# Linear attention: chunk states laid out as block-diagonal squares, and the masked products grouped

## The diff under test

The states of a group are also kept as three 128x128 squares (`state_sq`), zero outside the four 32x32 blocks on the diagonal. They are zeroed once at the start by GpSimd. For each group VectorE copies blocks 0 and 1, and ScalarE blocks 2 and 3. TensorE multiplies with whole squares in one stage `inter` after all masked products, in place of four small matmuls per chunk behind each chunk's masked product. In the list of the loop `k_turned` now stands ahead of `gated`, so ScalarE scales k before it squares the gated output. In the passage all four masked products stand together ahead of gate and energies, and `state` ahead of `norm_factors`.

```diff
@@ -167,6 +167,8 @@
             ldp = s1("ldp", [P, G])
             nw_p = s1("nw_p", [P, K])
 
+            state_sq = s1("state_sq", [P, C - 1, P])
+
             wq_raw = wdn[:, 4:12, :].rearrange("p f d -> p (f d)").bitcast(F32).rearrange("p (k d) -> p k d", k=K)
             wk_raw = (wgu[:, 0, 1:4, :].rearrange("p k f -> p (k f)").bitcast(F32)[:, 0:K * D]
                       .rearrange("p (k d) -> p k d", k=K))
@@ -205,6 +207,7 @@
             qd_ready = sem("qd_ready")
             sc_ps, probs_done, pv_done, og_done = sem("sc_ps"), sem("probs_done"), sem("pv_done"), sem("og_done")
             state_step, ogt_ready, sq_ready = sem("state_step"), sem("ogt_ready"), sem("sq_ready")
+            square_zero, square_done, square_half = sem("square_zero"), sem("square_done"), sem("square_half")
             ss_summed, ss_done, rs_ready = sem("ss_summed"), sem("ss_done"), sem("rs_ready")
             ogt_scaled, bc_done = sem("ogt_scaled"), sem("bc_done")
             oth_done, ot_done, wo_ps, y_done = sem("oth_done"), sem("ot_done"), sem("wo_ps"), sem("y_done")
@@ -275,6 +278,9 @@
                     if g in (1, 3):
                         st.append(("prep", b, (2, 5)[g // 2]))
                     st.append(("k",) + later)
+                    x_step = g == G - 2 and nb is not None
+                    if not x_step:
+                        st.append(("square", b, g))
                     if g >= 1:
                         st.append(("turned_back", b, g - 1))
                     for c in range(C):
@@ -282,10 +288,12 @@
                             st.append(("x", nb, c))
                         st.append(("values", b, g, c))
                         if c == 1:
+                            if x_step:
+                                st.append(("square", b, g))
                             st.append(("gate", b, g))
                         if c == 1 and g >= 1:
                             st.append(("ot", b, g - 1))
-                    st += [("gated", b, g), ("k_turned",) + later, ("norm_factors", b, g), ("prep", b, (1, 3, 4, 6)[g])]
+                    st += [("inter", b, g), ("k_turned",) + later, ("gated", b, g), ("norm_factors", b, g), ("prep", b, (1, 3, 4, 6)[g])]
                 return st
 
             def outputs_and_values(b, nb):
@@ -315,10 +323,11 @@
                 ctx = st.index(("values", b, g - 1, 1))
                 return [("X", "first loads")] + st[:weights] + [("X", "weights")] + st[weights:loads] + [
                     ("X", "loads")] + st[loads:ctx] + [("X", "ctx")] + st[ctx:] + [
-                    ("scores", b, g), ("probs", b, g), ("norm_factors", b, g - 1), ("X", "qk_hi"), ("state", b, g), ("X", "qk_lo"),
-                    ("prep", b, 4), ("values", b, g, 0), ("values", b, g, 1), ("gate", b, g), ("X", "en", 0, 1),
+                    ("scores", b, g), ("probs", b, g), ("X", "qk_hi"), ("state", b, g), ("norm_factors", b, g - 1), ("X", "qk_lo"),
+                    ("prep", b, 4), ("values", b, g, 0), ("values", b, g, 1), ("values", b, g, 2), ("values", b, g, 3), ("gate", b, g),
+                    ("square", b, g), ("X", "en", 0, 1),
                     ("turned_back", b, g - 1), ("ot_hi", b, g - 1), ("X", "soft", 0, 1), ("ot_lo", b, g - 1),
-                    ("X", "x1t", 0, 1), ("values", b, g, 2), ("values", b, g, 3), ("gated", b, g), ("X", "squares", 0),
+                    ("X", "x1t", 0, 1), ("inter", b, g), ("gated", b, g), ("X", "squares", 0),
                     ("X", "x1t_lo", 0, 1), ("X", "en", 2, 3), ("norm_factors", b, g), ("prep", b, 5), ("out_part", b, 0),
                     ("X", "x1t", 2, 3), ("out_part", b, 1), ("X", "soft", 2, 3), ("X", "x1t_lo", 2, 3),
                     ("X", "at", 0, 1), ("X", "at", 2, 3), ("out_part", b, 2), ("X", "xm_ps", 0), ("X", "squares", 1),
@@ -1304,6 +1313,7 @@
                         pool.sem_inc(prep_done, 1)
                         nc.gpsimd.memset(neg_half[:], -0.5)
                         nc.gpsimd.memset(eps_tile[:], EPS)
+                        nc.gpsimd.memset(state_sq[:], 0.0).then_inc(square_zero, 1)
                     elif part == 4:
 
                         for h in range(H):
@@ -1384,6 +1394,7 @@
                 def set_up(part):
                     if part == 0:
 
+                        act.sem_inc(square_done, 1)
                         act.dma_start(ldb[:], ld.rearrange("(a h) -> a h", a=1).to_broadcast([P, H])
                                       ).then_inc(ldb_loaded, 16)
                         for w, dst, src in (("wq", wq_raw, wq), ("wk", wk_raw, wk)):
@@ -1453,6 +1464,16 @@
                             mm = nc.scalar.activation(kn[:, :, r], turned[:, :, r], ACT.Identity,
                                                       scale=kdec_t[:, h:h + 1])
                         mm.then_inc(b5_done, 1)
+                    elif name == "square":
+                        g = a[0]
+                        if isinstance(b, int) and b == 0 and g == 0:
+                            act.wait_ge(square_zero, 1)
+                        act.wait_ge(b5_done, b5_read(b, b5_use("state", g)))
+                        act.wait_ge(og_done, 1 + b * G + g)
+                        for j in (2, 3):
+                            r = slice(j * HD, (j + 1) * HD)
+                            mm = nc.scalar.activation(state_sq[r, :, r], state[r, :, :], ACT.Copy)
+                        mm.then_inc(square_done, 1)
                     elif name == "gate":
                         act.wait_ge(b5_ps, b5_result(b, b5_use("gate", a[0])))
                         act.wait_ge(og_done, b * G + a[0] + 1)
@@ -1478,20 +1499,21 @@
                     if c == 0:
                         pe.wait_ge(og_done, 1 + b * G + g)
                         pe.wait_ge(probs_done, 1 + J * (b * G + g + 1))
-                    if c == 1:
-                        pe.wait_ge(qd_ready, b * G + g + 1)
-                        pe.wait_ge(b5_done, b5_read(b, b5_use("state", g)))
                     span = slice(c * P, (c + 1) * P)
                     for j in range(J):
                         cols = slice((g * J + j) * HD, (g * J + j + 1) * HD)
                         mm = nc.tensor.matmul(bank[4][j * HD:(j + 1) * HD, span], v[:, c, cols], probs[:, c, j, :],
                                               start=(c == 0), stop=(c == 0), skip_group_check=True)
-                    if c >= 1:
-                        for j in range(J):
-                            r = slice(j * HD, (j + 1) * HD)
-                            mm = nc.tensor.matmul(bank[4][r, span], state[r, c - 1, :], qd[r, g % 2, c - 1, :],
-                                                  start=False, stop=True, skip_group_check=True)
-                    mm.then_inc(pv_done, 1)
+                    if c == 0:
+                        mm.then_inc(pv_done, 1)
+
+                def inter(b, g):
+                    pe.wait_ge(qd_ready, b * G + g + 1)
+                    pe.wait_ge(square_done, 1 + b * G + g + 1)
+                    pe.wait_ge(square_half, b * G + g + 1)
+                    for c in range(1, C):
+                        nc.tensor.matmul(bank[4][:, c * P:(c + 1) * P], state_sq[:, c - 1, :], qd[:, g % 2, c - 1, :],
+                                         start=False, stop=True, skip_group_check=True).then_inc(pv_done, 1)
 
                 def stage(name, b, *a):
                     first_batch = isinstance(b, int) and b == 0
@@ -1565,6 +1587,8 @@
                         mm.then_inc(sc_ps, 1)
                     elif name == "values":
                         values(b, *a)
+                    elif name == "inter":
+                        inter(b, *a)
                     elif name == "k_turned":
                         g = a[0]
                         pe.wait_ge(qkv_done, qkv_read(b, pa_use("k", g)))
@@ -1733,6 +1757,7 @@
                         g = a[0]
                         m = b * G + g
                         dve.wait_ge(b5_ps, b5_result(b, b5_use("state", g)))
+                        dve.wait_ge(square_done, 1 + m)
                         nc.vector.tensor_copy(state[:, 0, :], bank[5][:, 0:HD]).then_inc(state_step, 1)
                         for c in range(1, C - 1):
                             dve.wait_ge(state_step, 2 * m + c)
@@ -1740,6 +1765,13 @@
                                 out=state[:, c, :], in0=state[:, c - 1, :], scalar=qdec[:, g, P - 1:P],
                                 in1=bank[5][:, c * HD:(c + 1) * HD], op0=ALU.mult, op1=ALU.add
                                 ).then_inc((state_step, b5_done)[c // (C - 2)], 1)
+                        if isinstance(b, int) and b == 0 and g == 0:
+                            dve.wait_ge(square_zero, 1)
+                        dve.wait_ge(b5_done, b5_read(b, b5_use("state", g)))
+                        for j in (0, 1):
+                            r = slice(j * HD, (j + 1) * HD)
+                            copied = nc.vector.tensor_copy(state_sq[r, :, r], state[r, :, :])
```

(1 more changed line is left out.)

## What the kernel has to compute

```python
def step(S, inp):
    qb, kb, vb = inp
    scores = jnp.einsum('bchd,bshd->bhcs', qb, kb) * D[None]
    o_intra = jnp.einsum('bhcs,bshd->bchd', scores, vb)
    o_inter = jnp.einsum('bchd,bhde->bche', qb, S) * q_decay[None, :, :, None]
    S_new = chunk_decay[None, :, None, None] * S + jnp.einsum('bshd,bshe->bhde', kb * k_decay[None, :, :, None], vb)
    return (S_new, o_intra + o_inter)
```

## Where the time went without the edit

| what | before |
|---|---|
| time, median of 3 runs | 618.53 us (618.19 to 620.19) |
| the profiled execution | 618.54 us, span 616.6 us |
| granted TensorE clock, mean share of full speed | 0.998 |
| busy TensorE / VectorE / GpSimd / ScalarE | 97% / 71% / 55% / 36% |
| chain that ended last: TensorE / VectorE / ScalarE | 86% / 6% / 4% |
| chain at the masked products (L1487) / at products with states (L1492) | 3% / 2% |

### One profiled run, no edit

How to read it: one execution, slowest core, us unless ns; L and a number is a source line. 1 busy time by engine, 2 the same in 40 slices (tenths; PEclk the granted TensorE clock), 3 DMA queues, 4 the chain that set the end, 5 groups by cost and what they waited for, 6 DMA issues and landing times.

```text
span 616.6 us, 11857 instructions
## 1 busy us (share of the span) xinstructions
PE 599.8 (97%) x4353; PEld 361.6 (59%) x4353; DVE 435.5 (71%) x779; ACT 223.2 (36%) x442; POOL 339.2 (55%) x345
## 2 busy tenths in 40 slices
PE   5999999999999999999999999999999999999996
PEld 4776687677876787667555444454444544444443
DVE  4858867787777866888976976878567686564434
ACT  6443430343124331448736611257202563023310
POOL 4169685869659675766655574442424433246333
PEclk9999999999999999999999999999999999999999
DMA  7703212241213312622352846328453150510001
GB/s 206 204 19 105 86 53 103 65 139 34 79 57 102 102 34 103 165 94 53 104 86 44 154 80 147 142 42 156 75 103 135 33 120 15 105 55 31 0 1 69
DMA packets 128753, 53.94 MB, mean 87 GB/s; under 512 B 97360, under 2 KB 112720, under 8 KB 128720
## 3 DMA queue, kind: packets, MB, share of 16 engines
q1 hardware_dynamic: 127520, 52.99, 33.5%
q10 hardware_dynamic: 1200, 0.53, 0.3%
HBM read 38.82 MB, written 14.68 MB: 87 GB/s over the span
## 4 chain that ended last, share of the span: by engine, by line
PE 86%; DVE 6%; ACT 4%; POOL 1%; issue 1%; DMA 1%; DVEq 0%; POOLq 0%; ACTq 0%
PE bank L945 23%; PE bank L1527 14%; PE bank L959 13%; PE bank L858 8%; PE bank L1538 7%; PE bank L1625 6%; PE bank L1487 3%; PE bank L1563 3%; PE bank L1492 2%; PE bank L1508 2%; PE bank L1547 1%; PE bank L1573 1%; PE bank L1590 1%; PE bank L1583 1%; DVE fu L1149 1%
## 5 line engine op out<-in xcount | busy, mean ns | idle before, releaser
L945 PE MATMUL bank<-x2t_hi,wgu 128*128 128x512 f16 x384 | 145.7, 379 | 0.9 <-DVE fu L1149 0.9
L945 PE MATMUL bank<-x2t_lo,wgu 128*128 128x512 f16 x384 | 145.5, 379 | 0.0
L716 POOL TENSOR_TENSOR fu_lo<-fu,fu_hi 128x512 f16<-128x512 f32 x48 | 57.2, 1192 | 102.4 <-ACT fu_hi L821 102.3
L959 PE MATMUL bank<-wdn,fu_hi 128*128 128x512 bf16 (+2 forms) x204 | 73.6, 367 | 0.7 <-POOL wdn L720 0.7
L959 PE MATMUL bank<-wdn,fu_lo 128*128 128x512 bf16 (+2 forms) x204 | 73.5, 366 | 0.0
L1365 POOL TENSOR_TENSOR rs<-ss_e,neg_half 128x16 f32<-128x16 f32 x16 | 48.5, 3033 | 40.5 <-DVE ss_e L1763 40.5
L945 PEld LDWEIGHTS bank<-x2t_hi,wgu 128*128 128x128 f16 x384 | 37.5, 98 | 48.9 <-DVE fu L1149 2.7
L827 ACT ACTIVATE th<-bank,tanh_scale 128x512 f32<-128x512 f32 x48 | 32.8, 683 | 86.2 <-PE bank L945 86.2
L945 PEld LDWEIGHTS bank<-x2t_lo,wgu 128*128 128x128 f16 x384 | 37.6, 98 | 43.6
L1342 POOL TENSOR_TENSOR raw<-raw,magic 128x512 f32<-128x512 f32 x36 | 50.6, 1406 | 15.2 <-DVE magic L1706 15.2
L1144 DVE SCALAR_TENSOR_TENSOR tu<-th,bank 128x512 f32<-128x512 f32 x48 | 32.7, 682 | 19.6 <-ACT th L827 19.5
(11 more groups left out here) (223 smaller groups left out, 1388.8 us busy)
## 6 DMA issues: line engine op xcount, KB each, us to landing
xy<-in_x_dram SPq DMA_DIRECT2D x32, 256.0 KB, 4.3
x_scratch<-xy SPq DMA_DIRECT2D x16, 256.0 KB, 3.2
x1n<-x_scratch SPq DMA_DIRECT2D x16, 256.0 KB, 4.0
out_dram<-y SPq DMA_DIRECT2D x15, 256.0 KB, 2.0
raw<-in_L_ffn_gate_w_dram SPq DMA_DIRECT2D x12, 256.0 KB, 2.7
raw<-in_L_ffn_up_w_dram SPq DMA_DIRECT2D x12, 256.0 KB, 2.9
raw<-in_L_ffn_down_w_dram SPq DMA_DIRECT2D x12, 256.0 KB, 2.6
x1b<-x_scratch SPq DMA_DIRECT2D x48, 64.0 KB, 2.3
```

The lines of the kernel that those rows point to most:

```text
L716: nc.gpsimd.tensor_tensor(fu_lo[:, f, :], fu[:, f % 2, :], fu_hi[:, f, :], ALU.subtract).then_inc(flo_done, 1)
L945: mm = nc.tensor.matmul(bank[first_bank + f % 2][:], wgu[:, w, k, f * P:(f + 1) * P], xt[:, k, :], start=(k + q == 0), stop=(k == K - 1 an ...
L959: mm = nc.tensor.matmul(bank[4 + t % 2 + h][:, cols], fa[:, f, t * P:(t + 1) * P], wdn[:, f, cols], start=(f + q == 0), stop=(f == FT - 1 ...
```

## Timing with the edit

New time over old: 1.0093, so slower.

| what | before | changed |
|---|---|---|
| time, median | 618.57 us (618.19 to 620.19) | 623.38 us (622.09 to 631.27) |
| ratio changed / before | | 1.0093, 95% interval 1.0063 to 1.0122 |
| the profiled execution | 618.54 us, span 616.6 us | 624.46 us, span 622.5 us |
| granted TensorE clock, mean | 0.998 | 0.990 |

The change made the kernel slower by 4.8 us at the median. The changed kernel also spreads more: its 15 runs cover 9 us, those of the kernel before 2 us. The ratio is that of the means (624.62 and 618.89 us), which the long runs pull up; that of the medians is 1.0078.

What follows compares the result with a forecast made beforehand. TensorE was taken to bound the stretch where the change acts. Its gains of 9.3 us, less about 1 us for full squares and 1.3 us for new waits, gave net 7.0 us: 611.5 us, range 607.5 to 616.0 us.

Steps and rivals of the forecast that it cites:

- 9.3 us of gain for TensorE: Sum of TensorE's savings: 6.0 us, 1.1 us, 0.75 us, a 0.91 us wait and a wait of about 0.5 us.
- TensorE bounds the stretch, and what its stream loses comes off the end nearly in full: Where the change acts, TensorE's matmuls follow with hardly a gap, so its savings should shorten the kernel nearly in full.
- 1.3 us for new waits of VectorE: Allowance for waits from VectorE's two added copies a group, with 0.6 us of mask slack in the group with x.
- 0.5 us for each group without x: Tile shape changes fall from seven to three at about 0.125 us each; twelve such groups save 6.0 us.
- A full square of 128 columns at 0.25 us: Estimate against 0.23 us for four small matmuls side by side; 48 squares cost about 1 us more.
- squares of 0.43 us: Slower case: weight loads not hidden, 48 squares cost 9.6 us more, ending about 620.5 us; chance of slower 0.07.
- The groups with x save 1.1 us: The three groups with x between their chunks lose three tile shape changes, saving 1.1 us.
- The last group saves six shape changes and a wait of 0.91 us: Six changes save 0.75 us; the 0.91 us wait goes because masked products no longer need the states.
- Scaling k earlier removes a wait of 0.5 us: Scaling k earlier was to remove a wait of about 0.5 us.

## Review

### Why the prediction was wrong

I predicted 611.5 us (607.5 to 616.0) with a chance of 0.84 for faster. The kernel became slower, 623.4 against 618.6 us. My sum was 9.3 us of gain for TensorE, less 1.0 us for the squares and 1.3 us for new waits. Measured, the gain was 2.1 us with VectorE's copies left out, in place of 8.3 us, and the copies cost 6.6 us, in place of 1.3 us.

**The main cause.** VectorE's two copies of each group's states bring VectorE behind TensorE. With these copies left out and all else kept, the kernel took 616.7 us, 6.6 us less, which is more than the whole loss of 4.8 us. That kernel leaves out what half of the heads get from earlier chunks; with all four blocks copied by ScalarE, and so nothing left out, it took 618.2 us, 5.2 us less than the changed kernel. The copies alone, put into the kernel before and read by nothing, made it 9.8 us slower (628.7 against 618.9 us). They occupy VectorE for 0.53 us a group. In the second group of a batch they also make the next operation of VectorE (the exponent mask of a weight piece, one of two "magic" operations a piece) start just behind the start of a GpSimd operation, and it takes 1.34 us in place of 0.75. In batch 1 the masks of the third group then start at 126.35 us in place of 125.05 us. TensorE waited 1.3 us for them in each of three batches and 2.7 us in the last, and in three places of the profiled execution its clock fell to 1.2 GHz after a wait. One of these is seen in the times of like steps: 3.28 us lost with it and 1.83 us without, so it cost 1.45 us. In the last batch a further operation of VectorE was held up in the same way, the scales' one on 128x12 words: 1.28 us in place of 0.31.

**TensorE bounds the stretch, and what its stream loses comes off the end nearly in full: this is the step that failed.** It was true only of a TensorE that stays as it is. In the third group of each batch, where the next batch's x is turned between the chunks, VectorE's masks were done 0.6 us before TensorE needed them, and a gain of 0.5 us in each of the two groups ahead uses up that room, copies or not. With the copies left out, the stretch from this group's scores to the next ones was still 0.43 us longer than before. When VectorE's magic operations were cut to 8 of 512 columns, this stretch was as long as before, and the change was worth 4.3 us (614.6 against 618.96 us with the same cut in the kernel before). The cut itself did nothing for the kernel before (618.96 against 618.7 us), but took 8.8 us off the changed one. So in this stretch the change moved the bound from TensorE to VectorE.

**1.3 us for new waits of VectorE: mis-sized.** The trace of the changed kernel has 6.6 us of waits for masks, 2.1 us for the low parts of x (what its rounded high parts leave over) and 2.3 us for the low parts of the energies' operands, 11 us together. I counted the copies' own time against a slack, group by group. I left out that the gain of TensorE eats the same slack, that the delay carries from one group into the next, and that an operation of VectorE takes longer where it starts inside one of GpSimd's.

**0.5 us for each group without x: right.** 11 such stretches, from one group's scores to the next, became 5.54 us shorter, 0.50 us each, in the changed kernel, and 5.57 us where VectorE was relieved.

**A full square of 128 columns at 0.25 us: right.** Three took 0.77 us, 0.257 us each. The way to a slower kernel that I named, squares of 0.43 us, did not come about. Its sum was off as well: 618.5 less 9.3, plus 9.6 and 1.3, is 620.1 us and not 620.5.

**The groups with x save 1.1 us: not so.** Even with VectorE relieved they saved 0.04 us in total. The squares in place of the small products are shorter (0.77 against three times 0.355 us), but TensorE then comes to the third x before VectorE has the low parts of the first, and loses 0.3 us there.

**The last group saves six shape changes and a wait of 0.91 us: wrong.** The stretch from its scores to the feed-forward part became 1.93 us longer, and 1.88 us longer with VectorE relieved. In the kernel before, TensorE starts the energies of the cross attention at 276.62 us, 0.05 us behind VectorE's end of the low parts that they need. The masked products' wait for the states ran beside VectorE's work on the way to that point, and taking it away gave TensorE only a later, longer wait, of 2.3 us. The new order of the stages in the last batch is not what costs, at the medians: without VectorE's copies the kernel took 616.74 us with the new order and 616.72 us with the old.

**Scaling k earlier removes a wait of 0.5 us: right in kind, and more important than I said.** Where the copies were added to the kernel before, with k scaled behind the square, TensorE waited 7.4 us for the scaled k in total. In the changed kernel no such wait is left.

What stays open: how much of the loss is due to the lower clock, step by step. Only one of its three stretches stands in a step with an undisturbed twin. The runs bound it: seven of the changed kernel's 15 took 622.1 to 622.5 us at a clock of 0.995 or 0.996, against 618.6 us, so most of the 4.8 us is there without it. That GpSimd holds up the magic operations is read from where they end (the last section has the rows); no run took GpSimd's operations away.

### What to carry to other kernels

Before you shorten the stream of the engine that bounds a kernel, read how far ahead the next engine is at each hand-over, and take the gain only up to that room; the room is used up by the gain as well as by the work that the change adds to the other engine. Work that seems small, here 0.5 us in a group of some 10 us, must be priced on the engine that is next in line, where it stands in its list and what it pushes into what. The same holds for a delay: here 0.70 us made an operation of VectorE start inside GpSimd's next operation and not inside the one before, and that cost another 0.59 us. A wait that vanishes is worth nothing where the same engine waits again right behind it for the engine that caused it: look for the next hand-over (an end at 276.57 and a start at 276.62 us) before you count it.

### What the runs showed of the hardware

The same VectorE operation, a tensor with a constant on 128x512 words, took 0.43 us where GpSimd was idle or in its operation on 128x16 words, and 0.75 to 1.44 us where it started beside GpSimd's operations on 128x512 words. GpSimd in the changed kernel at the time of the first magic operation above (116.91 to 118.25):

```profile
115.68 1.05 POOL L1377 TENSOR_TENSOR ogt<-ogt,rs 128x512 f32<-128x512 f32 x1
116.69 1.28 POOL L1352 TENSOR_TENSOR raw<-raw,magic 128x512 f32<-128x512 f32 x1
118.16 1.28 POOL L1358 TENSOR_TENSOR wgu<-raw,magic 128x512 f32 x1 [0.19 <-POOL raw L1352]
```

And in the kernel before, where the magic operation ran from 116.21 to 116.96:

```profile
115.62 1.05 POOL L1367 TENSOR_TENSOR ogt<-ogt,rs 128x512 f32<-128x512 f32 x1
116.63 1.45 POOL L1342 TENSOR_TENSOR raw<-raw,magic 128x512 f32<-128x512 f32 x1
```

GpSimd was busy beside both. What differs is which of its operations was under way when VectorE's began, and how much of it was left. Before, it was the one that ended at 116.67, and VectorE's ended 0.29 us later. In the changed kernel it was the next one, which ended at 117.97, and VectorE's ended 0.28 us later. All 34 magic operations of over 0.5 us in the two kernels ended 0.27 to 0.29 us behind the GpSimd operation in which they had begun. So they were held up until it was over, and not slowed in proportion. The kernels with short magic operations bear this out. This one has 8 columns; it takes 0.17 us where nothing holds it up, and ended 0.03 us behind GpSimd's operation here:

```profile
248.11 1.21 DVE L1730 TENSOR_SCALAR magic<-magic 128x8 f32<-128x8 f32 x1
248.01 1.28 POOL L1352 TENSOR_TENSOR raw<-raw,magic 128x512 f32<-128x512 f32 x1
```

The Trainium skill, "GPSIMD Engine Reference", section "Specifications", says that GpSimd's interfaces to SBUF are shared with VectorE and contend with certain of its operations; these traces agree, with 0.43 against 1.34 us.

A change of the shape of TensorE's tiles costs about 0.125 us: eight records of the masked products cost 0.35 us with a change and 0.23 us more when eight others of the same shape stand ahead of them. Between the squares and the turning of k, both in the full shape, no row shows such a cost apart: the turning takes 0.42 us behind the squares and 0.48 us behind the small products. The Trainium skill, "TensorEngine Tiling (Array Packing)", section "Key Properties", states that a change of tiling mode drains the engine. The trace agrees in that such changes cost time, these 0.125 us each; the draining itself is in no row.

In the profiled execution of the changed kernel TensorE's clock fell to 1.2 GHz after two waits of 1.3 and 0.7 us (granted clock 0.84 from 127 to 137.5 us), in one of three batches with the same two waits. In the other two batches it stayed at 2.4 GHz. I had counted waits of this size at their own length only.
